# A vision tower on one core: the low part of g is made from a second, fp32 copy that ScalarE writes to SBUF

## The chip, the core and the metric

The kernel runs on one core of a Trainium2 chip. The metric is the device time of one execution in microseconds. Before the change it was 1538.01 us, the median of 3 runs (1536.15 to 1539.61).

## The reference

```python
h = tok(x, channel_weights)                       # 128 images: 16x16 patch sums of 12 channels -> 196 tokens x 192
h = h + attn(layernorm(h), W_attn, b_attn)        # 12 heads of 16, causal
h = h + ffn(layernorm(h), ...)                    # 192 -> 768 gelu -> 192; 6 class tokens per image go through routed experts

def attn(x, W, b):
    q, k, v = heads(x @ W.T + b)
    att = einsum('bhqd,bhkd->bhqk', q / sqrt(hd), k)
    att = where(causal, maximum(att, 0), 0)        # relu in the place of a softmax
    return merge(einsum('bhqk,bhkd->bhqd', att, v))
```

The normalised token is a linear function of 12 channel sums and a bias, so q·k of a head is p' A p, with p the 13 numbers of a token and A a small matrix of that head. The kernel computes g = A p for two heads at a time and then the scores p·g. To keep fp32 accuracy with fp16 matmuls, every such operand is split into a high fp16 part and a low one (value minus high part), which lie in different partitions of one stack.

## The kernel before, in words

The work is one long software pipeline that is written out slot by slot. A slot is a pair of heads of an image (6 per image, 768 in all, line 41). Every engine's program is a loop over the same slots, from `FIRST_SLOT` to `LAST_SLOT`, in which fixed offsets (lines 52 to 60) say in which slot a step stands; engines are tied by counting semaphores alone, and each engine carries out its list in order. What matters here for two slots (one value of u, 384 in all):

- TensorE (line 830 on): `scores_k0(s)` (line 702) for both slots, `scores_k1` once (line 710), `g_product(u)` at the end of the odd slot, three slots ahead of its first use (line 686, two matmuls of 196 columns into the PSUM bank `g_ps`), and between them the value product, the attention product (`attend_v`, 48 fp32 matmuls an image), the two layers of the feed-forward part and the transposes. The helper `mm` gives all of them line 652.
- ScalarE (line 574 on): `copy_g_hi(u)` (line 539) rounds `g_ps` to fp16 in SBUF (`g_hi`, two buffers), first in its slot; behind it stand the copies of v and y, of the transposed stacks, and the two gelu passes of a chunk (lines 550 and 551).
- VectorE (line 1067 on): `split_g(u)` (line 987) first in its slot: it computes `g_hi * neg_lo + g_ps`, where the [128, 1] operand `neg_lo` is 0 on the rows of the high part and -1 on those of the low part, into `g_stack` (three buffers). Behind it stand `square_sums`, `h2_stats`, `x_low`, `residual`, `y_low`, `patch_sums` (line 1014, one reduction of 128x768 fp32 in two slots) and the masked relu of the scores (lines 993 and 999), which reads the score banks in PSUM. 
- GpSimd (line 517 on): `halve` (line 459) adds the two halves of each patch row group in SBUF ahead of `patch_sums`, `hid_low` (line 509) makes the low part of the gelu output, and small steps of the two layer norms. All that it reads and writes lies in SBUF.
- SyncE issues the loads of x (line 390), the stores and the small transfers of the class tokens.

`g_ps` is a single bank. In the kernel before, both of its readers must be through before the next product may overwrite it: `g_product(u)` waits for `g_split` to reach u, that is for VectorE's `split_g(u - 1)`, which itself comes after ScalarE's copy. Ahead of the slots, VectorE splits the weights of the feed-forward part (`split_weights`, lines 968 to 985) while GpSimd works on the first patches; some of these instructions (lines 972, 974, 978 and 983) read two tensors from SBUF. At the end, the class tokens go through their experts (lines 1107 to 1152), with GpSimd idle.

Of the kernel before, what the change touches and what calls it, by code (L numbers as in the profile page):

```python
# [7 lines left out]
F32 = mybir.dt.float32  # L8
F16 = mybir.dt.float16
BF16 = mybir.dt.bfloat16  # L10
ACT = mybir.ActivationFunctionType
ALU = mybir.AluOpType
# [3 lines left out]
TOK = SIDE * SIDE  # L16
# [96 lines left out]
def g_at(s, lead):  # L113

    u = (s + lead) // 2
    return u if (s + lead) % 2 == 0 and 0 <= u < NU else None
# [63 lines left out]
def wait(eng, sem, value):  # L180

    if value > 0:
        eng.wait_ge(sem, value)


def vit_tower_kernel(nc, d, out):
    with ExitStack() as ctx:
        def sb(name, shape, dt):
            return ctx.enter_context(nc.sbuf_tensor(name, shape, dt))

        def bank(name):
            return ctx.enter_context(nc.psum_tensor(name, [128, 512], F32))

        def sem(name):
            return ctx.enter_context(nc.semaphore(name))


        g_ps = bank("g_ps")
# [48 lines left out]
        p_tok = sb("p_tok", [TP, NT, 8, 16], F16)  # L247
        p_stack = sb("p_stack", [128, 2, RCOLS], F16)
        g_hi = sb("g_hi", [128, 2, 2 * TOK], F16)
        g_stack = sb("g_stack", [128, 3, 2 * TOK], F16)  # L250
        st0 = sb("st0", [128, S0_RING, 2 * TOK], F32)
        st1 = sb("st1", [K1, S1_RING, 4 * K1], F32)
# [79 lines left out]
        g_hi_set = sem("g_hi_set")  # L332
        g_split = sem("g_split")
# [202 lines left out]
        def _(act):  # L536
            a = nc.scalar

            def copy_g_hi(u):
                act.wait_ge(g_full, u + 1)  # L540
                wait(act, g_split, u - 1)
                a.activation(g_hi[:, u % 2, :], g_ps[:, 0:2 * TOK], ACT.Copy).then_inc(g_hi_set, 1)  # L542

            def gelu(n):
                b, m = divmod(n, MT)
# [28 lines left out]
            for s in range(FIRST_SLOT, LAST_SLOT):  # L574
                u = g_at(s, G_LEAD - 1)
                if u is not None:
                    copy_g_hi(u)
# [57 lines left out]
            for at in range(NATOM):  # L635
# [6 lines left out]
                for m in range(MT):  # L642
                    u = at * MT + m
# [6 lines left out]
        def _(pe):  # L650
            def mm(o, lhs_t, rhs, start=True, stop=True):
                return nc.tensor.matmul(o, lhs_t, rhs, start=start, stop=stop)  # L652
# [31 lines left out]


            def g_product(u):
                wait(pe, g_split, u)
                if u == 0:
                    pe.wait_ge(setup_v, A_DONE)
                b = 2 * u // PAIRS  # L690
                pe.wait_ge(p_stack_set, ((b + 1) * TOK - 1) // BT + 1)
                c = b % IMGS * TOK
                for j in range(2):
                    pair = (2 * u + j) % PAIRS
                    ins = mm(g_ps[:, j * TOK:(j + 1) * TOK], a_stack[:, pair * 128:(pair + 1) * 128], p_stack[:, 0, c:c + TOK])
                ins.then_inc(g_full, 1)
# [133 lines left out]
            for s in range(FIRST_SLOT, LAST_SLOT):  # L830
                if 0 <= s < SLOTS:
                    scores_k0(s)
                turns = m_turns(s)
                for what, n in turns[0:1]:
                    if (what, n) in M_BEFORE:
                        pe.wait_ge(emptied[M_BEFORE[what, n][0]], M_BEFORE[what, n][1] + 1)
                    products[what](n)
                if 0 <= s < SLOTS and s % 2 == 1:
                    scores_k1(s // 2)
                if image_at(s, V_SLOT) is not None:  # L840
                    v_product(image_at(s, V_SLOT))
                if image_at(s, AV_SLOT) is not None:
                    attend_v(image_at(s, AV_SLOT))
                chunk = block_in(s, FC1_SLOTS)
                if chunk is not None:
                    fc1(MT * chunk[0] + chunk[1])
                tile = fc2_at(s)
                if tile is not None:
                    fc2(*tile)
                for what, n in turns[1:]:  # L850
                    pe.wait_ge(emptied[M_BEFORE[what, n][0]], M_BEFORE[what, n][1] + 1)
                    products[what](n)
                if g_at(s, G_LEAD) is not None:
                    g_product(g_at(s, G_LEAD))
# [47 lines left out]
        def _(dve):  # L902
# [84 lines left out]
            def split_g(u):  # L987
                dve.wait_ge(g_hi_set, u + 1)
                wait(dve, k1_full, u - 2)
                v.scalar_tensor_tensor(g_stack[:, u % 3, :], g_hi[:, u % 2, :], neg_lo[:, 0:1],  # L990
                                       g_ps[:, 0:2 * TOK], ALU.mult, ALU.add).then_inc(g_split, 1)

            def relu_k0(s):
                dve.wait_ge(scores_full, s + 1)
# [72 lines left out]
            for s in range(FIRST_SLOT, LAST_SLOT):  # L1067
                if s == HEADS_SLOT:
                    make_head_matrices()
                if s == A_SLOT:  # L1070
                    make_a_stack()
                if s == WEIGHTS_SLOT:
                    split_weights()
                u = g_at(s, G_LEAD - 2)
                if u is not None:
                    split_g(u)
                if block_at(s, VAR_SLOT) is not None:
                    square_sums(block_at(s, VAR_SLOT))
                found = block_in(s - 1, H2_SLOTS)
                if found is not None:  # L1080
                    h2_stats(2 * found[0] + found[1])
                found = block_in(s - 1, XT_SLOTS)
                if found is not None:
                    x_low(2 * found[0] + found[1])
                found = fc2_at(s, 1)
                if found is not None and found[1] % 2 == 1:
                    residual(found[0], found[1] // 2)
                if image_at(s, AV_SLOT + 2) is not None:
                    y_low(image_at(s, AV_SLOT + 2))
                n = half_at(s, SUM)  # L1090
                if n is not None:
                    patch_sums(n)
                if 0 <= s < SLOTS:
                    relu_k0(s)
                if 0 <= s < SLOTS and s % 2 == 1:
                    relu_k1(s // 2)
# [44 lines left out]
            for a in range(NATOM):  # L1141
                r = 0 if a < 3 else 1
                for j, n in enumerate(ATOM_TOKENS[a]):
                    u = CANDS_BEFORE[a] + j
# [61 lines left out]
```

## Time and profile before

| what | value |
|---|---|
| median of 3 runs | 1538.01 us |
| the profiled execution's own time | 1536.91 us |
| its span, first to last instruction | 1535.1 us |
| granted TensorE clock, mean | 0.99 |
| TensorE matmul busy | 1379.2 us (90%) |
| VectorE busy | 1354.2 us (88%) |
| GpSimd busy | 1263.9 us (82%) |
| ScalarE busy | 933.5 us (61%) |

Busy shares are means over the whole span: the first 74 us are setup and the last 125 us the last block and the class tokens. The profile names VectorE DVE, ScalarE ACT, GpSimd POOL, and splits TensorE into matmuls (PE) and weight loads (PEld). Matmuls are pipelined and their ends are modelled, so that a busy PE is not PE at its peak. Successive VectorE instructions overlap by some hundredths of a microsecond at their ends.

### The profile page before, as it was taken

How to read it: one execution, taken by the hardware profiler on the slowest of the kernel's cores; microseconds unless marked ns; L12 is line 12 of the kernel's file. 1: busy time of each engine (PE TensorE's matmuls, PEld its weight loads, DVE VectorE, ACT ScalarE, POOL GpSimd, SP SyncE). 2: the span in 40 equal slices, each digit the busy share in tenths (PEclk: the TensorE clock that was granted, in tenths of full speed). 3: DMA queues.
4: the chain of work that ended last, by engine and by line, in shares of the span. 5: the costliest groups of instructions: out<-in, count | busy, mean ns of one | idle time of the engine just before them, and what ended most of it. 6: DMA issues, size and time to landing. Idle time of an engine off the chain costs nothing.

```text
span 1535.1 us, 47862 instructions
## 1 busy us (share of the span) xinstructions
PE 1379.2 (90%) x17854; PEld 1050.4 (68%) x17854; DVE 1354.2 (88%) x2849; ACT 933.5 (61%) x1976; POOL 1263.9 (82%) x1230
## 2 busy tenths in 40 slices
PE   7167999899999998999999999999999999999988
PEld 2145677777776777777777777777777767777667
DVE  2889999999999999999999999999999999987242
ACT  0135766667666666766666766667566665676531
POOL 4677998989999998999998999999999998863410
PEclk9988999999999999999999999999999999999999
DMA  7687777777777877777777777787787877760010
GB/s 253 256 289 253 233 252 237 242 243 241 242 263 228 258 235 247 249 247 262 236 241 232 249 251 250 238 262 239 231 260 241 266 234 229 244 177 28 25 49 16
DMA packets 89883, 342.62 MB, mean 223 GB/s; under 512 B 9897, under 2 KB 37559, under 8 KB 89336
## 3 DMA queue, kind: packets, MB, share of 16 engines
q1 hardware_dynamic: 89656, 339.56, 68.4%
q8 instruction: 147, 2.41, 0.6%
q14 instruction: 80, 0.66, 0.1%
HBM read 318.48 MB, written 19.86 MB: 220 GB/s over the span
## 4 chain that ended last, share of the span: by engine, by line
PE 49%; DVE 29%; issue 13%; ACT 6%; DMA 1%; POOL 1%; DVEq 0%; SPq 0%; ACTq 0%; POOLq 0%
PE f_ps L652 24%; PE y_ps L652 10%; DVE st L996 7%; DVE pooled L1022 6%; PE s_ps L652 6%; DVE g_stack L990 5%; PE g_ps L652 3%; DVE st L1002 3%; DVE y_t L1012 2%; PE k_ps L652 2%; DVE bn L1040 2%; ACT gelu L550 1%; PE m_ps L652 1%; ACT p_stack L596 1%; ACT hid L551 1%
## 5 line engine op out<-in xcount | busy, mean ns | idle before, releaser
L463 POOL TENSOR_TENSOR x_ring<-x_ring 128x768 f32<-128x768 f32 x392 | 707.1, 1816 | 33.0 <-DVE minus_half L943 19.2
L996 DVE SCALAR_TENSOR_TENSOR st<-s_ps,mask_k 128x392 f32<-128x392 f32 x768 | 424.3, 553 | 21.7 <-PE s_ps L652 20.8
L513 POOL TENSOR_TENSOR hid<-gelu,hid 128x512 f16<-128x512 f32 x294 | 339.7, 1160 | 51.1 <-ACT hid L551 50.5
L1022 DVE TENSOR_REDUCE pooled<-x_ring 128x6 f32<-128x768 f32 x392 | 367.4, 939 | 6.6 <-POOL x_ring L463 6.5
L542 ACT ACTIVATE g_hi<-g_ps 128x392 f16<-128x392 f32 x384 | 191.2, 498 | 235.9 <-PE g_ps L652 235.0
L652 PE MATMUL f_ps<-w_hi,hid 128*128 128x192 f16 x2352 | 322.7, 246 | 0.0
L652 PE MATMUL f_ps<-w_lo,hid 128*128 128x192 f16 x1176 | 289.3, 246 | 0.0
L652 PE MATMUL s_ps<-g_stack,p_stack 128*128 128x196 f16 x1536 | 255.2, 251 | 15.6 <-DVE st L996 14.8
L990 DVE SCALAR_TENSOR_TENSOR g_stack<-g_hi,neg_lo,g_ps 128x392 f16<-128x392 f16 x384 | 234.2, 610 | 15.9 <-ACT g_hi L542 15.7
L652 PE MATMUL f_ps<-x_hi,w_hi 128*128 128x512 f16 x588 | 224.0, 381 | 2.1 <-ACT hid L551 2.0
L652 PE MATMUL f_ps<-x_hi,w_lo 128*128 128x512 f16 x588 | 223.3, 380 | 0.0
L550 ACT ACTIVATE gelu<-f_ps,b 128x512 f32<-128x512 f32 x294 | 201.9, 687 | 30.9 <-PE f_ps L652 29.8
L652 PEld LDWEIGHTS f_ps<-w_hi,hid 128*128 128x128 f16 x2352 | 215.1, 98 | 0.2
L652 PE MATMUL y_ps<-st,v 128*32 128x196 f32 (+1 forms) x6144 | 206.9, 284 | 0.0
L551 ACT ACTIVATE hid<-f_ps,b 128x512 f16<-128x512 f32 x294 | 202.4, 689 | 0.0
L652 PEld LDWEIGHTS y_ps<-st,v 128*32 128x32 f32 (+1 forms) x6144 | 154.4, 112 | 48.5 <-issue 14.9
L652 PE MATMUL g_ps<-p_stack,a_stack 128*128 128x196 f16 x768 | 131.1, 253 | 62.7 <-DVE g_stack L990 61.4
L652 PEld LDWEIGHTS s_ps<-g_stack,p_stack 128*128 128x128 f16 x1536 | 135.1, 99 | 63.9 <-issue 26.0
L1002 DVE SCALAR_TENSOR_TENSOR st<-k_ps,mask_k 68x272 f32<-68x272 f32 x384 | 163.7, 426 | 0.0
L652 PEld LDWEIGHTS g_ps<-p_stack,a_stack 128*128 128x128 f16 x768 | 59.3, 98 | 120.9 <-DVE g_stack L990 95.8
L652 PE MATMUL k_ps<-g_stack,p_stack 128*68 128x68 f16 x1536 | 115.8, 199 | 0.0
L652 PEld LDWEIGHTS f_ps<-w_lo,hid 128*128 128x128 f16 x1176 | 115.0, 98 | 0.0
(171 smaller groups left out, 2053.4 us busy)
## 6 DMA issues: line engine op xcount, KB each, us to landing
x_ring<-in_x SPq DMA_DIRECT2D x392, 768.0 KB, 5.0
out<-o_tok SPq DMA_DIRECT2D x49, 384.0 KB, 5.9
x_ring<-in_a_in_t SPq DMA_DIRECT2D x2, 1440.0 KB, 12.7
cx<-xhat SPq DMA_DIRECT2D x124, 4.5 KB
ch<-h_tok SPq DMA_DIRECT2D x124, 4.5 KB
a_out_early<-in_a_out_t SPq DMA_DIRECT2D x1, 1440.0 KB, 19.0
a_out_late<-in_a_out_t SPq DMA_DIRECT2D x1, 1440.0 KB, 20.6
y_t<-in_gate SPq DMA_DIRECT2D x1, 1152.0 KB, 6.1
```

What stands on the lines that cost most here:

```text
L463: p.tensor_tensor(w[:, :, 0:PIX // 2], w[:, :, 0:PIX // 2], w[:, :, PIX // 2:PIX], ALU.add).then_inc(x_halved, 1)
L513: p.tensor_tensor(hid[:, b % 2, 1, m, :], gelu32[:, n % GELU_RING, :], hid[:, b % 2, 0, m, :], ALU.subtract).then_inc(hid_set, 1)
L542: a.activation(g_hi[:, u % 2, :], g_ps[:, 0:2 * TOK], ACT.Copy).then_inc(g_hi_set, 1)
L550: a.activation(gelu32[:, n % GELU_RING, :], src, ACT.Gelu, bias=b1[:, m:m + 1], scale=1.0 / WSCALE)
L551: a.activation(hid[:, b % 2, 0, m, :], src, ACT.Gelu, bias=b1[:, m:m + 1], scale=1.0 / WSCALE).then_inc(gelu_set, 1)
L652: return nc.tensor.matmul(o, lhs_t, rhs, start=start, stop=stop)
L990: v.scalar_tensor_tensor(g_stack[:, u % 3, :], g_hi[:, u % 2, :], neg_lo[:, 0:1], g_ps[:, 0:2 * TOK], ALU.mult, ALU.add).then_inc(g_split, 1)
L996: v.scalar_tensor_tensor(st0[:, s % S0_RING, :], s_ps[s % 2][:, 0:2 * TOK], 0.0, mask_k0[:, :], ALU.max, ALU.mult).then_inc(relu0_set, 1)
L1002: v.scalar_tensor_tensor(st1[:, q % S1_RING, :], k1_ps[0:K1, 0:4 * K1], 0.0, mask_k1[:, :], ALU.max, ALU.mult).then_inc(relu1_set, 1)
L1012: v.tensor_tensor(y_t[:, 1, :, c:c + TOK], ps, y_t[:, 0, :, c:c + TOK], ALU.subtract).then_inc(y_lo_set, 1)
L1022: v.tensor_reduce(pooled[:, b % 2, i // 2, c:c + HCH], w[:, :, 0:PIX // 2], AX.X, ALU.add).then_inc(x_pooled, 1)
L1040: ins = v.bn_stats(bn2[:, k, :], h2_tok[:, b % H2_RING, k * EMB:(k + 1) * EMB])
```

## The change

ScalarE's step for g gets a second instruction of the same shape that writes g in fp32 to a new SBUF tile `g_all` with two buffers; the semaphore that says that g is copied is raised behind the second one. VectorE's `split_g` reads `g_all` in the place of `g_ps`. `g_product` then waits for ScalarE's copies and no longer for VectorE's split.

```diff
         g_hi = sb("g_hi", [128, 2, 2 * TOK], F16)
+        g_all = sb("g_all", [128, 2, 2 * TOK], F32)
...
             def copy_g_hi(u):
                 act.wait_ge(g_full, u + 1)
                 wait(act, g_split, u - 1)
-                a.activation(g_hi[:, u % 2, :], g_ps[:, 0:2 * TOK], ACT.Copy).then_inc(g_hi_set, 1)
+                a.activation(g_hi[:, u % 2, :], g_ps[:, 0:2 * TOK], ACT.Copy)
+                a.activation(g_all[:, u % 2, :], g_ps[:, 0:2 * TOK], ACT.Copy).then_inc(g_hi_set, 1)
...
             def g_product(u):
-                wait(pe, g_split, u)
+                wait(pe, g_hi_set, u)
...
                 v.scalar_tensor_tensor(g_stack[:, u % 3, :], g_hi[:, u % 2, :], neg_lo[:, 0:1],
-                                       g_ps[:, 0:2 * TOK], ALU.mult, ALU.add).then_inc(g_split, 1)
+                                       g_all[:, u % 2, :], ALU.mult, ALU.add).then_inc(g_split, 1)
```

## Rows read from the trace of the kernel before

**Rows 1.** Busy time of each engine in two stretches (us from the span's start).
```profile
core 0: us, PE busy (x) PEld busy (x) DVE busy (x) ACT busy (x) POOL busy (x), PEclk, DMA share, GB/s
74.00:1410.00 1336.00, 1235.43 (x16844) 947.29 (x16843) 1273.70 (x2700) 881.02 (x1882) 1195.56 (x1173) 0.99 0.75 240
...
300.00:1200.00 900.00, 844.88 (x11586) 651.83 (x11587) 866.47 (x1837) 604.93 (x1290) 835.13 (x815) 1.00 0.77 246
```

**Rows 2.** Waits, whole span: engine and line, whom it waited for, us, times, longest.
```profile
ACT g_hi L542 <- PE g_ps L652: 235.0, 213, 3.3
...
PE g_ps L652 <- DVE g_stack L990: 61.4, 94, 1.5
...
DVE g_stack L990 <- ACT g_hi L542: 15.7, 20, 1.5
```

**Rows 3.** Costliest groups: count | busy us, mean ns | idle before, releaser.
```profile
L542 ACT ACTIVATE g_hi<-g_ps 128x392 f16<-128x392 f32 x384 | 191.2, 498 | 235.9 <-PE g_ps L652 235.0
...
L990 DVE SCALAR_TENSOR_TENSOR g_stack<-g_hi,neg_lo,g_ps 128x392 f16<-128x392 f16 x384 | 234.2, 610 | 15.9 <-ACT g_hi L542 15.7
...
L550 ACT ACTIVATE gelu<-f_ps,b 128x512 f32<-128x512 f32 x294 | 201.9, 687 | 30.9 <-PE f_ps L652 29.8
...
L551 ACT ACTIVATE hid<-f_ps,b 128x512 f16<-128x512 f32 x294 | 202.4, 689 | 0.0
```

**Rows 4.** Timeline from 703 to 714 us: three splits, their copies, GpSimd beside them.
```profile
703.04 0.50 ACT L542 ACTIVATE g_hi<-g_ps 128x392 f16<-128x392 f32 x1 [0.83 <-PE g_ps L652]
...
704.24 1.82 POOL L463 TENSOR_TENSOR x_ring<-x_ring 128x768 f32<-128x768 f32 x1
...
704.68 0.61 DVE L990 SCALAR_TENSOR_TENSOR g_stack<-g_hi,neg_lo,g_ps 128x392 f16<-128x392 f16 x1
...
707.90 0.34 POOL L491 CAST p_tok<-pn 128x192 f16<-128x192 f32 x1
...
708.18 0.61 DVE L990 SCALAR_TENSOR_TENSOR g_stack<-g_hi,neg_lo,g_ps 128x392 f16<-128x392 f16 x1
...
709.97 3.59 POOL L463 TENSOR_TENSOR x_ring<-x_ring 128x768 f32<-128x768 f32 x2
...
710.12 0.50 ACT L542 ACTIVATE g_hi<-g_ps 128x392 f16<-128x392 f32 x1 [0.28 <-PE g_ps L652]
...
711.38 0.61 DVE L990 SCALAR_TENSOR_TENSOR g_stack<-g_hi,neg_lo,g_ps 128x392 f16<-128x392 f16 x1
```

**Rows 5.** A VectorE group at the end, 1400 to 1535 us, GpSimd idle.
```profile
L1151 DVE SCALAR_TENSOR_TENSOR o_tok<-xhat,wgt,o_tok 128x192 f32<-128x192 f32 x6 | 2.5, 419 | 0.2
```

**Rows 6.** Timeline of VectorE during setup: start us, duration us, instruction.
```profile
55.90 2.44 DVE L972 SCALAR_TENSOR_TENSOR w_lo<-hid,w_hi 128x768 f16<-128x768 f32 x1
...
60.67 1.36 DVE L978 SCALAR_TENSOR_TENSOR w_lo<-hid,w_hi 128x1152 f16<-128x1152 f32 x1
...
63.35 1.84 DVE L983 SCALAR_TENSOR_TENSOR b_stack<-b_raw,b_tmp 1x192 f16<-1x192 f32 x1
```

**Rows 7.** Timeline of GpSimd in the same stretch, setup.
```profile
55.64 1.88 POOL L463 TENSOR_TENSOR x_ring<-x_ring 128x768 f32<-128x768 f32 x1 [1.12 <-DMA x_ring<-in_x]
57.60 0.83 POOL L480 TENSOR_SCALAR var<-square 128x4 f32<-128x4 f32 x1
...
60.75 1.40 POOL L485 TENSOR_TENSOR pn<-pooled,rstd 128x48 f32<-128x48 f32 x1
...
63.16 1.81 POOL L463 TENSOR_TENSOR x_ring<-x_ring 128x768 f32<-128x768 f32 x1
...
64.94 1.91 POOL L463 TENSOR_TENSOR x_ring<-x_ring 128x768 f32<-128x768 f32 x1
```

**Rows 8.** GpSimd groups from 74 to 1410 us.
```profile
L463 POOL TENSOR_TENSOR x_ring<-x_ring 128x768 f32<-128x768 f32 x374 | 675.0, 1816 | 0.6 <-DMA x_ring<-in_x 0.4
L513 POOL TENSOR_TENSOR hid<-gelu,hid 128x512 f16<-128x512 f32 x277 | 320.1, 1160 | 29.4 <-ACT hid L551 28.7
L482 POOL TENSOR_TENSOR rstd<-var,minus_half 128x4 f32<-128x4 f32 x48 | 49.4, 1029 | 4.0
```

## The prediction, made before the changed kernel was timed

> **What bounds the kernel now.** I read the profile's page first, then the busy time by stretch, then the waits, then the groups by line, and last the timeline of the few places where the trace holds an instruction of the new kind.
>
> The busy time by stretch [rows 1] leaves out setup and tail. From 74 to 1410 us (1336 us, in which 383 of the 384 splits lie) VectorE is busy 1273.7 us, TensorE 1235.4, GpSimd 1195.6 and ScalarE 881.0. In the undisturbed middle VectorE has 866.5 of 900 us, 96%. So VectorE bounds the main part: what is added to one of its instructions is added to the end, save what its idle 62.3 us (1336 less 1273.7) can swallow. TensorE and GpSimd are close behind (94% and 93% of the middle), so VectorE can't gain much alone. ScalarE has room.
>
> The waits [rows 2] show what the change aims at. TensorE stands 61.4 us in 94 waits at the product of g for VectorE's split. But in TensorE's order the next instruction is `scores_k0` of the next slot, which waits for the very same split. ScalarE waits 235.0 us for g in 213 cases, so it mostly copies as soon as g is there. VectorE waits for that copy only 20 times, 15.7 us in all.
>
> **The change, part by part.**
>
> (1) TensorE's wait for the split at `g_product` goes; a wait for ScalarE's two copies, which stand one slot earlier, takes its place, behind which nothing new is late. What is late next is `scores_k0`, on the same split: the 61.4 us mostly move there. What is gained is that the two matmuls of g run ahead of that wait. This is off VectorE's path; I count 0, the cover being that VectorE's own idle time is 62.3 us in the whole main part, which is also the upper end of any gain.
>
> (2) ScalarE's second copy. The copy takes 498 ns [rows 3]; the gelu passes show that an fp32 destination costs no more than fp16 (687 and 689 ns), so 498 again: 384 x 0.498 = 191 us. In the main part ScalarE goes to 1072 of 1336 us, 80%, not a bound. What it does is to make the signal for the split, and everything behind it in ScalarE's list (copies of v, y and the stacks, gelu), 0.5 us later. In the timeline [rows 4] the copies end at 703.54 and 710.62 and their splits start at 704.68 and 711.38: 1.14 and 0.76 us of slack, more than 0.5. Ends: 0 where all are like these, and 40 us where besides the 20 waits there are [rows 2] three times as many near ones (80 x 0.5). The row nearest is the 20 waits themselves: 20 x 0.5 = 10 us. I take **+10**.
>
> (3) The split's own length. Now 610 ns for 392 columns [rows 3]. The new form reads both tensors from SBUF. The same form with a [128, 1] scalar took 419 ns for 192 columns with GpSimd idle [rows 5]; without such a scalar 1.36 us for 1152 columns (line 978) [rows 6]. The price of a column comes from (4): 1.04 ns. So the fixed part is 419 - 200 = 219 ns, or 1360 - 1200 = 160 ns, and the split takes 627 or 568 ns. Against 610 that is +7 us or -16 us over 384. The first is the nearer form: **+7**. The Trainium skill, "VectorE: DVE Perf Modes", section on the trn2 errata, has a fixed 58 cycles for SBUF to SBUF and 120 for PSUM to SBUF; by that the split would save 62 cycles, an estimate of 65 ns or 25 us in all, and the sum below would be 32 us lower.
>
> (4) Who else uses SBUF. This is the term that decides. The split before reads one tensor from SBUF and one from PSUM. Line 972 reads two from SBUF, 768 columns, and took 2.44 us, from 55.90 to 58.34, where 1152 columns took 1.36 [rows 6]. GpSimd's `halve` ran from 55.64 to 57.52 [rows 7]; the VectorE instruction ended 0.82 us behind it. Line 983, a single row of 192 columns, took 1.84 us, from 63.35 to 65.19; a `halve` ran from 63.16 to 64.97, and 0.22 us later the VectorE instruction was done. So each stood until GpSimd's instruction had ended and did its columns then: (0.82 - 0.22) / (768 - 192) = 1.04 ns a column, and 0.02 us besides. It goes the other way too: `var` of line 480 took 0.83 us beside line 972 and ended 0.09 us behind it; line 485 took 1.40 us and ended 0.12 us behind line 978; and the `halve` at 64.94 took 1.91 us where its mean is 1.816 [rows 7, 8]. VectorE got in between two `halve`s that stood back to back, so it waits for one instruction at most. The Trainium skill, "SBUF — State Buffer", section "Who interferes with whom", says the same of an instruction with two SBUF inputs: it takes the read port that VectorE shares with GpSimd, as an exclusive lock for the whole instruction. By that rule, the trace agrees.
>
> The price: a split that starts when GpSimd's instruction has r left ends 0.02 + 392 x 1.04 = 0.43 us behind it, instead of 0.61 after its start; it is r - 0.18 us longer, if that is above 0. Averaged over all moments of an instruction of length T, the expected extra is (T - 0.18)²/2 per T of time. The timeline [rows 4] shows the split at no fixed phase: r = 1.38 (704.68 against 706.06), 0.06 (708.18 against 708.24) and 0.39 (711.38 against 711.77, the first of two). From [rows 8]: `halve` 374 x (1.816 - 0.18)²/2 = 500; `hid_low` 277 x (1.160 - 0.18)²/2 = 133; the power step of line 482 48 x (1.029 - 0.18)²/2 = 17; together 650 us². Per split that is 650 over the length of the main part: 650/1336 = 0.49 us at today's tempo, 186 us for 383. As the main part stretches by D, GpSimd's share of it falls: D = 383 x 650/(1336 + D) gives D = 166. The shorter GpSimd instructions, and the second power step like the first, are left out; I give them 5. So **+171**. Ends: half of it, 85, if the splits come to lie at the ends of GpSimd's instructions; 191 at today's tempo.
>
> (5) GpSimd is held up in turn, 0.43 us a split at most: 165 us. 1196 + 165 = 1361 of 1502 us: as much idle time as now, 141 us. It costs nothing more while that holds.
>
> (6) What is swallowed: VectorE's idle 62.3 us. A third of it, **-20**, by choice: with VectorE slower, its waits for others shrink, but the lock also makes GpSimd's results later. Ends 0 and -62.
>
> The loads of x are issued by SyncE behind VectorE's sums; they come later with them and are not on the path.
>
> **Sum.** 171 + 10 + 7 - 20 = +168 us. The profiled execution took 1536.9 us (span 1535.1 and 1.8 around it), 1.1 under the median of the runs: 1536.9 + 168 = **1705 us**. All low ends give 85 + 0 - 16 - 62 = +7, all high ones 191 + 40 + 7 = +238.
>
> **The rivals.**
> - A, no lock for this form: the port is shared with no loss when the inputs are fp16 and fp32 of this size. Then only (2), (3) and (6) are left, 10 + 7 - 20 = -3: 1534 us, and with (3) at its lower end 1511. It decides if the split's mean stays under 0.63 us. Against it: lines 972 and 983 have that very mix of types [rows 6]. Chance 0.05, of which 0.03 faster by over 0.2%, about what a measurement of this kernel can tell from no change.
> - B, GpSimd becomes the bound too: today's 140 us of its idle time are waits for data and stay, and each split holds it 0.63 us. 1196 + 383 x 0.63 + 140 = 1577: +241, 1778 us. For it: GpSimd is at 93% in the middle [rows 1]. It decides from the point where `patch_sums` waits for `halve` by tens of us. Chance 0.15.
> - C, the two engines fall into step: after a split both start anew, and the next split falls near the end of a GpSimd instruction. (4) is worth 85: 1619 to 1622 us. Against it: VectorE's list between splits varies. Chance 0.15.
> - D, ScalarE's delay decides and the lock doesn't: (2) at its high end, 40 + 7 - 20: 1564 us. Against it: slack in [rows 4]. Chance 0.03.
>
> **How the numbers follow.** My forecast, VectorE's waits for GpSimd on the path at about their random size, has 0.62 and spans 1650 to 1760 by itself. With B and C the range 1620 to 1785 leaves out A, D and thin tails, under 0.2. Slower by over 0.2%: 0.62 + 0.15 + 0.15 + 0.03 = 0.95; same 0.02; faster 0.03.
>
> **What the changed profile would show.** If right: line 990's successor goes from 610 ns with hardly any spread (it can't be seen in its idle time, but in its own duration) to a mean of about 1.07 us (0.63 + 0.44), from 0.6 up to 2.3; VectorE's busy time up by some 180 us; each long split ends 0.43 us behind a GpSimd instruction; GpSimd's mean durations up; the wait of TensorE at `g_ps` gone and found again at `s_ps`; ScalarE's busy time up 191 us. Wrong: a mean near 0.63 (A), VectorE waiting long for GpSimd's `halve` (B) or for ScalarE's copy (D), or a mean near 0.85 (C).

## The result, and the profile after the change

The changed kernel takes 1684.7 us (median of 4 runs, 1684.0 to 1688.3), the kernel before, measured beside it, 1538.6: a ratio of 1.096, 95% interval 1.0941 to 1.0978, or 146 us more. The profiled execution took 1684.5 us, its span is 1682.7 us (+147.6). The lines of the changed kernel stand one to two further down in the file: the split is line 992, the copies 543 and 544, the helper of the matmuls 654.

The busy times of the changed kernel's page (whole span), and the main part, 74 to 1560 us:

```profile
PE 1415.0 (84%) x17854; PEld 1044.2 (62%) x17854; DVE 1511.9 (90%) x2849; ACT 1074.8 (64%) x2360; POOL 1392.4 (83%) x1230
```

```profile
core 0: us, PE busy (x) PEld busy (x) DVE busy (x) ACT busy (x) POOL busy (x), PEclk, DMA share, GB/s
74.00:1560.00 1486.00, 1274.63 (x16886) 943.68 (x16890) 1430.76 (x2703) 1023.35 (x2268) 1326.13 (x1176) 0.98 0.68 216
...
300.00:1350.00 1050.00, 909.22 (x12102) 678.57 (x12101) 1020.36 (x1917) 730.62 (x1616) 964.43 (x851) 0.99 0.69 220
```

Read against [rows 1]: VectorE is still the bound (1020.4 of 1050 us in the middle, 97%). Over the span its busy time rose from 1354.2 to 1511.9 us, +157.7, and its idle time fell from 180.9 to 170.8 us, -10.1; the two make the +147.6 of the span. Such a sum comes out for every engine; what points at VectorE is that it has 97% of the middle and that its added busy time alone covers the loss. It was not the only engine near its limit: TensorE had 94% of the middle before the change and has 87% now (909.2 of 1050 us), and its granted clock, 1.00 before in the middle and 0.99 now, hardly moved. Whether the added time is VectorE's own work is for the experiments to show. The costliest groups of the changed kernel show which instruction it is:

```profile
L464 POOL TENSOR_TENSOR x_ring<-x_ring 128x768 f32<-128x768 f32 x392 | 770.1, 1976 | 34.7 <-DVE minus_half L945 19.7
L998 DVE SCALAR_TENSOR_TENSOR st<-s_ps,mask_k 128x392 f32<-128x392 f32 x768 | 422.5, 550 | 10.6 <-PE s_ps L654 10.1
L992 DVE SCALAR_TENSOR_TENSOR g_stack<-g_hi,neg_lo,g_all 128x392 f16<-128x392 f16 x384 | 392.4, 1022 | 33.4 <-ACT g_all L544 32.3
L514 POOL TENSOR_TENSOR hid<-gelu,hid 128x512 f16<-128x512 f32 x294 | 366.4, 1250 | 48.6 <-ACT hid L553 48.6
...
L544 ACT ACTIVATE g_all<-g_ps 128x392 f32<-128x392 f32 x384 | 192.1, 500 | 0.0
```

The split went from 610 to 1022 ns [rows 3]: 384 x 0.412 = 158 us, all of VectorE's added work. The relu of line 998, whose inputs are unchanged, takes 550 ns. On GpSimd, the same `halve` went from 1816 to 1976 ns and `hid_low` from 1160 to 1250 [rows 8]. The reading, which experiments 3, 5 and 6 test, is that both sides wait for each other and that the profile books the waits as busy time. The view of the one line speaks for a wait and against a slower instruction, by the spread (minimum, median, maximum in ns; before, 600, 609 and 625):

```profile
L992 DVE SCALAR_TENSOR_TENSOR g_stack<-g_hi,neg_lo,g_all x384: 604/782/2253, 77.5 to 1559.3; 128x392 f16<-128x392 f16 x192
```

The timelines of VectorE and GpSimd near 800 us of the changed kernel show single cases:

```profile
801.56 1.93 DVE L992 SCALAR_TENSOR_TENSOR g_stack<-g_hi,neg_lo,g_all 128x392 f16<-128x392 f16 x1
...
806.48 0.61 DVE L992 SCALAR_TENSOR_TENSOR g_stack<-g_hi,neg_lo,g_all 128x392 f16<-128x392 f16 x1
```

```profile
801.26 3.92 POOL L464 TENSOR_TENSOR x_ring<-x_ring 128x768 f32<-128x768 f32 x2
805.14 1.15 POOL L514 TENSOR_TENSOR hid<-gelu,hid 128x512 f16<-128x512 f32 x1
806.26 0.93 POOL L501 TENSOR_SCALAR var<-mv 128x4 f32<-128x4 f32 x1
```

The first split starts at 801.56, 0.30 us into a `halve`, which by the usual 1.81 us ends at 803.07; the split ends at 803.49, 0.42 us behind it. It got in between two `halve`s, and the second of them is the longer one (3.92 us for the two, where two took 3.59 in [rows 4]). The second split starts at 806.48, 0.22 us after GpSimd's small step of line 501, and takes its bare 0.61 us all the same; now GpSimd pays: its step took 0.93 us where 0.23 is normal, and ended at 807.19, 0.10 us behind the split.

So the instruction that started first does not always win. The clearest case is a `halve` that had been under way for 0.20 us:

```profile
780.10 0.61 DVE L992 SCALAR_TENSOR_TENSOR g_stack<-g_hi,neg_lo,g_all 128x392 f16<-128x392 f16 x1
...
779.90 2.50 POOL L464 TENSOR_TENSOR x_ring<-x_ring 128x768 f32<-128x768 f32 x1
```

The split took 0.61 us and the `halve` 2.50 instead of 1.81; it ended 1.69 us behind the split. In the trace of the changed kernel 23 of the 384 splits got ahead in this way, all of them up to 0.29 us after the start of GpSimd's instruction, and each made that instruction 0.51 to 0.78 us longer. Another 25 that started as soon after it were held up; what decides between the two stays open. 219 splits took more than 0.65 us.

The waits of the changed kernel:

```profile
PE s_ps L654 <- DVE g_stack L992: 139.3, 159, 2.9
...
DVE g_stack L992 <- ACT g_all L544: 32.3, 39, 2.0
```

TensorE's 61.4 us at the product of g [rows 2] are gone and stand at `scores_k0`, one instruction further on, grown to 139.3 us because the split is later. VectorE's wait for ScalarE doubled, from 15.7 to 32.3 us.

### The profile page after: what moved, and what is told of

Read it like the earlier page. It is cut to its first block, busy times and chain, and to the rows that moved or that the text cites. A ratio compares the mean times of both kernels' runs of the same rounds, so it can differ in the third digit from the quotient of the medians.

```text
span 1682.7 us, 48246 instructions
## 1 busy us (share of the span) xinstructions
PE 1415.0 (84%) x17854; PEld 1044.2 (62%) x17854; DVE 1511.9 (90%) x2849; ACT 1074.8 (64%) x2360; POOL 1392.4 (83%) x1230
## 4 chain that ended last, share of the span: by engine, by line
DVE 35%; PE 27%; issue 19%; POOL 12%; ACT 5%; DMA 1%; DVEq 0%; SPq 0%; ACTq 0%; POOLq 0%
PE f_ps L654 14%; DVE st L998 9%; DVE g_stack L992 9%; DVE pooled L1024 7%; POOL x_ring L464 6%; PE y_ps L654 5%; PE s_ps L654 4%; DVE st L1004 3%; POOL hid L514 2%; DVE bn L1042 2%; DVE y_t L1014 2%; ACT gelu L552 1%; PE k_ps L654 1%; DVE x_lo L1056 1%; ACT hid L553 1%
## 5 line engine op out<-in xcount | busy, mean ns | idle before, releaser
L464 POOL TENSOR_TENSOR x_ring<-x_ring 128x768 f32<-128x768 f32 x392 | 770.1, 1976 | 34.7 <-DVE minus_half L945 19.7
L998 DVE SCALAR_TENSOR_TENSOR st<-s_ps,mask_k 128x392 f32<-128x392 f32 x768 | 422.5, 550 | 10.6 <-PE s_ps L654 10.1
L992 DVE SCALAR_TENSOR_TENSOR g_stack<-g_hi,neg_lo,g_all 128x392 f16<-128x392 f16 x384 | 392.4, 1022 | 33.4 <-ACT g_all L544 32.3
L514 POOL TENSOR_TENSOR hid<-gelu,hid 128x512 f16<-128x512 f32 x294 | 366.4, 1250 | 48.6 <-ACT hid L553 48.6
L654 PE MATMUL s_ps<-g_stack,p_stack 128*128 128x196 f16 x1536 | 260.1, 253 | 173.6 <-DVE g_stack L992 139.3
L654 PEld LDWEIGHTS s_ps<-g_stack,p_stack 128*128 128x128 f16 x1536 | 118.4, 98 | 276.3 <-DVE g_stack L992 186.0
L544 ACT ACTIVATE g_all<-g_ps 128x392 f32<-128x392 f32 x384 | 192.1, 500 | 0.0
L616 ACT ACTIVATE xhat<-h_tok,shift,rstd 128x192 f32<-128x192 f32 x196 | 95.0, 542 | 50.9 <-POOL shift L508 50.8
```

The costliest lines, as they stand in the source:

```text
L464: p.tensor_tensor(w[:, :, 0:PIX // 2], w[:, :, 0:PIX // 2], w[:, :, PIX // 2:PIX], ALU.add).then_inc(x_halved, 1)
L514: p.tensor_tensor(hid[:, b % 2, 1, m, :], gelu32[:, n % GELU_RING, :], hid[:, b % 2, 0, m, :], ALU.subtract).then_inc(hid_set, 1)
L544: a.activation(g_all[:, u % 2, :], g_ps[:, 0:2 * TOK], ACT.Copy).then_inc(g_hi_set, 1)
L616: ins = a.activation(xhat[:, k, :], h2_tok[:, b % H2_RING, k * EMB:(k + 1) * EMB], ACT.Identity, bias=shift2[:, k:k + 1], scale=rstd2[:, k ...
L998: v.scalar_tensor_tensor(st0[:, s % S0_RING, :], s_ps[s % 2][:, 0:2 * TOK], 0.0, mask_k0[:, :], ALU.max, ALU.mult).then_inc(relu0_set, 1)
```

## The experiments

All ratios are to the kernel before on the same chip, with the 95% interval.

**1. The lifted wait undone.** The changed kernel, with the product waiting for the split again.

```diff
-                wait(pe, g_hi_set, u)
+                wait(pe, g_split, u)
```

> The changed kernel with g_product waiting for VectorE's split again, as before the change; the two copies and the fp32 operand stay. Theory L (VectorE is the bound and the split's wait for GpSimd is the cost): the lifted wait gave nothing, so 1685 us within 8, the split's mean again 1.02 us, and TensorE's wait is found at g_ps again. Rival P (the lifted wait gave back up to its 61 us and hides a larger loss): 1700 to 1745 us.

Measured: 1693.0 us, 1.1006 (1.0988 to 1.1023), against 1.096 (1.0941 to 1.0978) with the wait lifted. To settle this small difference, both were run once more side by side:

> The first experiment again, now beside the changed kernel on one chip: there the lifted wait seemed to be worth 8 us. If so, 1689 to 1696 us and 6 to 10 us over the next run; if it is worth nothing, within 3 us of it.

> The changed kernel itself beside the run before it: 1683 to 1688 us.

Measured: 1691.3 us, 1.0987 (1.0972 to 1.1002), and 1687.5 us, 1.0963 (1.0942 to 1.0983). The lifted wait is worth 4 us here, between the two expectations, and 8 us in the first comparison; the intervals overlap in the second. It is a small gain or none, and it doesn't hide a larger loss: rival P falls. TensorE's wait is back at g_ps (167.2 us in 179 waits), which says that it was the same lateness in another place.

**2. The second copy alone.** The kernel before, with both copies (and the tile `g_all`, whose line is left out here) and the signal behind the second; the split still reads g from PSUM and the product waits for it.

```diff
-                a.activation(g_hi[:, u % 2, :], g_ps[:, 0:2 * TOK], ACT.Copy).then_inc(g_hi_set, 1)
+                a.activation(g_hi[:, u % 2, :], g_ps[:, 0:2 * TOK], ACT.Copy)
+                a.activation(g_all[:, u % 2, :], g_ps[:, 0:2 * TOK], ACT.Copy).then_inc(g_hi_set, 1)
```

> The kernel before with ScalarE's second copy alone: VectorE waits for it but reads g from PSUM as before. Theory L: 1538 + 0 to 20 us, the split's mean stays 0.61 us. Rival D (the later signal and the fuller ScalarE are the cost): most of the 146 us is here, 1600 us or more.

Measured: 1562.8 us, 1.0159 (1.0144 to 1.0174), +24 us: a little over what was expected, a sixth of the loss and not most of it. The split keeps its 611 ns, and VectorE's wait for ScalarE makes up the sum:

```profile
DVE g_stack L992 <- ACT g_all L544: 39.4, 52, 1.9
```

That is 23.7 us more than the 15.7 of [rows 2].

**3. A second SBUF operand alone.** The kernel before, ScalarE and all waits untouched; this kernel leaves g itself out of the stack.

```diff
                 v.scalar_tensor_tensor(g_stack[:, u % 3, :], g_hi[:, u % 2, :], neg_lo[:, 0:1],
-                                       g_ps[:, 0:2 * TOK], ALU.mult, ALU.add).then_inc(g_split, 1)
+                                       mask_k0[:, :], ALU.mult, ALU.add).then_inc(g_split, 1)
```

> The kernel before with one operand of the split changed: in the place of g from PSUM it reads the causal mask, fp32 in SBUF, so g is left out of the stack. No second copy, all waits as before. Theory L: the split's mean goes from 0.61 to about 1.0 us and the time to 1660 to 1690 us. Rival D: about 1538 us, since nothing of ScalarE is changed.

Measured: 1669.5 us, 1.0854 (1.0837 to 1.087), +131 us, with one address changed.

```profile
L990 DVE SCALAR_TENSOR_TENSOR g_stack<-g_hi,neg_lo,mask_k 128x392 f16<-128x392 f16 x384 | 380.7, 992 | 17.2 <-ACT g_hi L542 16.9
```

The split takes 992 ns with VectorE's wait for ScalarE as before (16.9 us). Rival D falls. With experiments 1 and 2 the parts add up: 131 + 24 - 8 (or - 4) = 147 to 151, and 146 were measured.

**4. Shorter instructions on GpSimd, in the changed kernel.** The whole work, in smaller pieces.

```diff
-                p.tensor_tensor(w[:, :, 0:PIX // 2], w[:, :, 0:PIX // 2], w[:, :, PIX // 2:PIX],
-                                ALU.add).then_inc(x_halved, 1)
+                c = HCH // 2
+                p.tensor_tensor(w[:, 0:c, 0:PIX // 2], w[:, 0:c, 0:PIX // 2], w[:, 0:c, PIX // 2:PIX], ALU.add)
+                p.tensor_tensor(w[:, c:, 0:PIX // 2], w[:, c:, 0:PIX // 2], w[:, c:, PIX // 2:PIX],
+                                ALU.add).then_inc(x_halved, 1)
```

> The changed kernel with each halve on GpSimd cut into two instructions of half the size (about 0.97 us each). Theory L, with the cost going by the square of the length of GpSimd's instructions: 784 x (0.97 - 0.18)^2/2 = 245 in the place of 500 us2, so the split's mean falls from 1.02 to about 0.86 us and 50 to 60 us of the 146 come back if GpSimd does not become the bound by its 45 us of extra fixed cost: 1625 to 1650 us. Rival C or any cost that does not go by their length: the split stays near 1.02 us and the time is 1685 us or more.

Measured: 1688.7 us, 1.097 (1.0952 to 1.0988): no gain, where 1625 to 1650 us were expected, though the split's mean fell even below the 0.86 us expected.

```profile
L994 DVE SCALAR_TENSOR_TENSOR g_stack<-g_hi,neg_lo,g_all 128x392 f16<-128x392 f16 x384 | 311.7, 812 | 84.5 <-ACT g_all L546 84.1
```

```profile
300.00:1350.00 1050.00, 912.01 (x12031) 673.05 (x12030) 953.03 (x1902) 723.03 (x1606) 1021.58 (x1117) 0.99 0.69 218
```

The split fell from 1022 to 812 ns, which gave VectorE 81 us back, and the middle shows it at 953.0 of 1050 us. But GpSimd, the last busy time in the row, is at 1021.6 us, 97%: it has become the bound (rival B of the prediction, made to come true). The chain of work that ended last, followed back through the page of the profile, says the same by its shares of the span:

```profile
POOL 63%; PE 16%; DVE 9%; issue 8%; ACT 2%; DMA 1%; SPq 0%; DVEq 0%; POOLq 0%; ACTq 0%
```

In the changed kernel 12% of it ran over GpSimd. VectorE feels GpSimd's lateness indirectly: ScalarE waits 127.2 us for GpSimd's step of the second layer norm, where it waited 50.8 in the changed kernel, and VectorE then waits 84.1 us for ScalarE's copies. The control of this experiment is the same edit in the kernel before:

> The kernel before with each halve cut into two instructions, the control of the fourth experiment. There the split fell to 0.81 us but the time stayed at 1689 us. If GpSimd has become the bound there by its own extra cost alone, this kernel rises as well, to 1570 us or more; if it takes both, the extra instructions and the lock, this one stays within 1538 to 1560 us.

Measured: 1549.3 us, 1.007 (1.0055 to 1.0085), +10.7 us, the split at 610 ns:

```profile
POOL 32%; PE 32%; DVE 19%; issue 11%; ACT 5%; DMA 1%; DVEq 0%; SPq 0%; POOLq 0%; ACTq 0%
```

So the loss of experiment 4 takes both, the extra instructions and the lock. GpSimd's own extra cost is not free, though: without any lock GpSimd is already level with VectorE in the middle (1006.1 and 999.3 of 1050 us) and has 32% of the chain, where it had 1% before. GpSimd is busy 1318.9 us in the control and 1479.8 us in experiment 4: 161 us more, or 0.42 us for each of 384 splits.

**5. One SBUF operand, but the fp32 one.** Experiment 2, with the roles of the operands exchanged (the lines that go are those of experiment 2); this kernel leaves the low part of g out.

```diff
-                v.scalar_tensor_tensor(g_stack[:, u % 3, :], g_hi[:, u % 2, :], neg_lo[:, 0:1],
-                                       g_ps[:, 0:2 * TOK], ALU.mult, ALU.add).then_inc(g_split, 1)
+                v.scalar_tensor_tensor(g_stack[:, u % 3, :], g_ps[:, 0:2 * TOK], neg_lo[:, 0:1],
+                                       g_all[:, u % 2, :], ALU.mult, ALU.add).then_inc(g_split, 1)
```

> As the second experiment (both copies, product waits for the split), but the split reads g_all in fp32 from SBUF and, in the place of g_hi, g from PSUM: one SBUF tensor as before the change, only the fp32 one. The low part of g is left out (it comes out as 0). Theory L, in which the count of SBUF inputs matters and not their type: split 0.61 to 0.63 us, time as with the copy alone, 1558 to 1570 us. Rival (reading the fp32 copy from SBUF is what costs): split about 1.0 us, 1685 us or more.

Measured: 1563.7 us, 1.0164 (1.0147 to 1.0181), the same as experiment 2.

```profile
L992 DVE SCALAR_TENSOR_TENSOR g_stack<-g_ps,neg_lo,g_all 128x392 f16<-128x392 f32 x384 | 236.1, 615 | 39.6 <-ACT g_all L544 39.0
```

The very tile that the changed kernel reads costs nothing when it is the only one from SBUF. The number of tensors from SBUF decides, and not which of the two it is.

**6. GpSimd's long instruction cut away**, with and without the change; both kernels leave most of the sum of the two halves out.

```diff
-                p.tensor_tensor(w[:, :, 0:PIX // 2], w[:, :, 0:PIX // 2], w[:, :, PIX // 2:PIX],
+                p.tensor_tensor(w[:, :, 0:1], w[:, :, 0:1], w[:, :, PIX // 2:PIX // 2 + 1],
```

> The kernel before with halve cut to one element of each patch row group, so that the sum of the second half of the pixels is left out and GpSimd loses about 1.6 us of each of its 392 longest instructions. It is the partner of the next run. Both theories: VectorE stays the bound, 1510 to 1538 us.

> The changed kernel with the same cut halve. Theory L: of the 650 us2 of the sum 150 are left and the split's mean falls to about 0.72 us; 383 x 150 / 1400 = 40 us and 15 to 20 us of ScalarE's delay over its partner, so 45 to 65 us more than the run before it. Rival (a cost of the change that does not hang on GpSimd's instructions): it stays about 146 us above its partner.

Measured: 1531.6 us, 0.9952 (0.9937 to 0.9967), and 1569.8 us, 1.02 (1.0184 to 1.0215). The change costs 38 us here and not 146, a little under the 45 to 65 expected: take GpSimd's `halve` away and three quarters of the loss go with it. The split in the second:

```profile
L992 DVE SCALAR_TENSOR_TENSOR g_stack<-g_hi,neg_lo,g_all 128x392 f16<-128x392 f16 x384 | 264.3, 688 | 33.5 <-ACT g_all L544 32.5
```

688 ns, or 30 us in all over the 234.2 us of its partner without the change, beside 17 us more wait for ScalarE. And the median of these splits, which read two SBUF tensors with GpSimd mostly out of the way, is 614 ns, so the form itself costs nothing that shows.

**7. What the second copy delays.** ScalarE has as many instructions as in experiment 2, whose two lines are those that go here, but VectorE's signal is raised ahead of the second one, which reads g_hi.

```diff
-                a.activation(g_hi[:, u % 2, :], g_ps[:, 0:2 * TOK], ACT.Copy)
-                a.activation(g_all[:, u % 2, :], g_ps[:, 0:2 * TOK], ACT.Copy).then_inc(g_hi_set, 1)
+                a.activation(g_hi[:, u % 2, :], g_ps[:, 0:2 * TOK], ACT.Copy).then_inc(g_hi_set, 1)
+                act.wait_ge(g_hi_set, u + 1)
+                a.activation(g_all[:, u % 2, :], g_hi[:, u % 2, :], ACT.Copy)
```

> The kernel before with a second ScalarE instruction of the same size that reads g_hi in place of g_ps and stands behind the signal to VectorE: ScalarE's list is as full as in the second experiment, but the split's signal comes as early as before the change. It parts the 24 us that the second copy cost there: if they are the later signal of the split, most of them go and VectorE's wait for the copy falls from 39 back to about 16 us, 1540 to 1547 us; if they are what stands behind the copy in ScalarE's list, it stays at 1558 us or more.

Measured: 1567.5 us, 1.0188 (1.0174 to 1.0202), no less than experiment 2. Even with the signal as early as before, VectorE waits more for ScalarE, at two places:

```profile
DVE g_stack L993 <- ACT g_hi L543: 27.6, 38, 1.6
DVE x_lo L1057 <- ACT x_hi L626: 27.4, 29, 4.7
```

The first was 15.7 and the second 16.7 us before the change. So a fuller list on ScalarE costs time even where the signal stands as early as before; the likely way is that everything in the list comes later, `copy_g_hi` of the next pair too. The runs don't part this cleanly from the later signal: this second instruction takes 531 ns, not 500, and waits for the first, and the wait at `x_lo` was 14.8 us in experiment 2, so that the two lose their time in part at different places. The same with the second instruction still reading PSUM has no result, because VectorE and ScalarE would then read one bank at the same time with nothing that orders them.

## Why the prediction was right, and which terms were off

1705 us were predicted and 1684.7 measured: +168 against +146. By the prediction's own steps:

- **(4) the lock, +171.** The mechanism is as stated in the main: two tensors from SBUF make the split wait for the GpSimd instruction under way, and experiments 3, 5 and 6 show it (a second SBUF operand alone +131 us; one SBUF operand none; without `halve` the change costs 38 us). The price of a wait holds too: over the 219 long splits of the changed kernel, r - 0.18 adds up to 155 us, and they took 159 us more than 604 ns each. The size is 158 us, 13 less than the 171. Two parts of the term were wrong. First, it let GpSimd win whenever it had started; the 23 splits that got ahead would have waited 23 us by the term. Second, it gave the power step of line 482 a share (17 of the 650 us²). In the changed trace 17 splits started beside a power step (lines 483 and 505) with more than 0.18 us of it left, up to 0.84 us where nothing lengthened the step, and none took more than 0.63 us: it holds no split up, though two of the splits made the step itself 0.67 us longer.
- **(3) the split's own length, +7.** It is about 0. The shortest of the changed kernel takes 604 ns and the shortest before 600; experiment 5 has 615 with the fp32 operand. The fixed part, or the price of a column, both taken from instructions of other widths, was carried over wrongly; the runs don't say which. The 65 ns that the split would save by the estimate from the Trainium skill's fixed costs for PSUM and SBUF ("VectorE: DVE Perf Modes", errata section) did not appear either: the shortest splits of the two forms are 4 ns apart.
- **(2) ScalarE's second copy, +10.** Mis-sized: it costs 24 us alone (experiment 2), and in the changed kernel VectorE's wait for the copy grew by 16.6 us. The step that failed here is that only the 20 splits that waited already would wait longer. 52 wait in experiment 2, and in experiment 7, with the signal as early as before, the fuller list alone raises VectorE's wait for the copy from 15.7 to 27.6 us, which two rows of the timeline with 1.14 and 0.76 us of slack could not show.
- **(6) swallowed, -20.** VectorE's idle time fell by 10.1 us in all. The wait for the copy is a part of that time and grew by 16.6, so the rest of it fell by 26.7.
- **(1) the lifted wait, 0.** 4 to 8 us of gain, at the edge of what can be measured. The wait is found at `scores_k0`, as was said.
- **(5) GpSimd held up, 0.43 us a split and 165 us at most.** A single split can cost it more, 0.69 us at 779.90. The total stayed below: its busy time rose by 128.5 us here and by 161 between experiments 4 and 8. In the main part it is idle 160 of 1486 us, as against 140 of 1336: not the bound. Rival B is close, though: experiment 4 reached it with 55 us more work of GpSimd's own (1318.9 us busy in its control, 1263.9 before).

The sum shows where the number was right by merit and where by luck. Lock and length, which are VectorE's busy time, were 178 us and are 158: that is the whole miss of 20. Copy and swallowed part, which are its idle time, were +10 - 20 = -10 and came to -10.1; but each was about 7 us too small (+16.6 and -26.7), and the two misses cancel, which is luck.

Rival A is ruled out by the 1022 ns, D by experiment 3, and B by GpSimd's 964.4 of 1050 us in the middle of the changed kernel, 92%. C is ruled out by the 1022 ns too, where it had about 850, and by the phases themselves: r - 0.18 over all 384 splits of the changed kernel adds up to 184 us, against 181 us that splits at random moments of the same GpSimd instructions would give. The law of squares gives the direction and the rough size at three lengths of `halve`: for full, half and almost none the mean split is 1022, 812 and 688 ns, and the formula with the sum of 650, about 395 and 150 us² gives 1.05, 0.87 and 0.71 us. The measured waits are 6% below it at the full length and about a fifth below at the other two. Splits that get ahead of a GpSimd instruction are a part of that: there are 23 in the changed kernel and 76 in experiment 4, where they would have waited 23 and 51 us.

## What to carry to other kernels

Before moving an operand of a VectorE instruction from PSUM to SBUF, count its SBUF tensors and look at what GpSimd does at that time: with a second one, each such instruction waits on average about the sum of (T - its setup)²/2 over GpSimd's instructions, divided by the time they are spread over, which goes by the square of their length. Here this estimate was 7% too high with the long `halve` and nearly 30% with shorter ones; in part that is because some instructions get ahead of GpSimd's. Look for an instruction of the new form anywhere in the trace, even in the setup: here three such rows out of the setup gave the largest term of the sum to within a tenth. Such rows don't stand for every GpSimd instruction: the power step, which the sum counted, held nothing up. Cutting GpSimd's instructions shorter makes VectorE's waits shorter, but in these runs it gained no time, as GpSimd had no room.

## What the runs showed of the hardware

- A split that was held up ends 0.42 to 0.43 us behind GpSimd's instruction although it takes 0.61 us alone: that fits a start of 0.18 us that passes during the wait. In turn, a held-up GpSimd step of 0.23 us ends 0.10 us behind VectorE's (0.93 us in all), and a held-up `halve` of 1.81 us ends 1.69 us behind it (2.50 us in all).
- A split that starts up to 0.29 us after GpSimd's instruction can still get ahead of it: 23 of 384 in the changed kernel.
- GpSimd's power step (128x4, 1.04 us, line 505 of the changed kernel) holds no split up: with 0.66 us of it left, a split took 0.61 us (at 501.12 us).
- Between two GpSimd instructions that stand back to back, VectorE gets its turn: the longest split is 2253 ns, one `halve` and its own 0.43 us.
- ScalarE's copy of 392 columns takes 499 ns from PSUM to fp16, 500 to fp32, and 531 ns from SBUF (experiment 7).
